# Second graph layer: softmax shares read from PSUM by the message product, transposes of that bank behind it

## The chip, the cores and the metric

One core of a Trainium2 chip runs the whole kernel in one launch. The metric is the device time of a run in microseconds. The kernel before was run three times: 2051.65, 2054.97 and 2058.42 us, median 2054.97. A further, profiled execution took 2052.67 us.

## The reference, cut to what matters

Two graph layers on 3125 nodes with 128 features and 103125 edges sorted by their destination. Only the second layer is touched:

```
kj, vj = k[src] + e, v[src] + e                      # e = edge_attr @ We, 4 heads of 32
alpha = einsum('ehc,ehc->eh', q[dst], kj) / sqrt(32)
ex = exp(alpha - amax[dst])                          # amax: largest alpha of the destination
agg = segment_sum(vj * (ex / denom[dst]), dst)       # denom: segment_sum of ex
out = agg + x @ Wskip + bskip;  then a two-layer MLP with gelu on out
```

The kernel sums `ex * vj` and, with a 33rd column of ones per head, `ex` itself, and divides at the end.

## The kernel before, in words

Edges are cut into visits: 128 edges against one block of 128 nodes. A group is 8 visits, and there are 104 groups. The second layer's loop has 104 slots, written out as 8 slots, a hardware loop over 8 slots, and 8 slots (`slots`, `slot1` of each engine). Each engine has its own program in a fixed order written by hand, and semaphores join them. In slot g:

- GpSimd issues 8 indirect gathers (L753) that bring 128 rows of k and v each into a ring of four groups. The ring's list of rows is refilled by a small VectorE copy (L1143) in the slot that used it.
- VectorE adds the edge part from PSUM to k and v (L1131, L1132), multiplies k with q of the destination (`half`, L1140) and reduces to a score per head (L1146), half a group at a time.
- TensorE fetches q of the destination by one-hot matmuls (`q_half`, L1701), transposes the one-hots of the next group (L1784) and multiplies its edge attributes with We (L1790).
- Six slots later the group's message product and sums follow: VectorE multiplies v by the softmax share of its edge and head (`msg_of`, L1115), TensorE sums the eight visits into PSUM (`sums_of`, L1775), and one slot later VectorE adds that to the node sums (`evac_of`, L1094).

The softmax works on chunks of 32 visits, four slots, with scores turned so that heads and visits lie on partitions. Its steps are spread over the next slots (`stages`): in a slot with s % 4 = 0, TensorE transposes the scores (`scores_t`, L1756). In the next slot VectorE scans for the largest score (`ends_of`, L1061 and L1062), TensorE turns the chunk's ends (`ends_t`), ScalarE copies them, VectorE chains them to the chunk before (`reach_of`), TensorE turns the result into a column (`inlet_t`, L1748) and VectorE forms the differences (`diff_of`, L1083 to L1086). ScalarE takes the exponent. In the slot after, s % 4 = 2, TensorE transposes the exponents back (`ex_t`, L1741), ScalarE copies them from PSUM to SBUF as `share` (`share_of`, L1428), TensorE makes the scale of the sums so far (`scale_t`, L1768 and L1769) and VectorE applies it (`scale_of`, L1105). The products of the next four slots read `share`.

All these small transposes write one PSUM bank, `aside`, of 512 columns: 0 to 127 scores, then exponents, 128 to 383 the ends, and a few columns from 384 for inlet and scale. After the loop the last groups and the last chunk are written out by hand (`msg_last`, `sums_last`), and the final divide and MLP follow.

Of the kernel before, what the change touches and what calls it, by code (L numbers as in the profile page):

```python
# [39 lines left out]
def gnn_kernel(nc, x, src, dst, edge_attr, edge_weight, w_mix, log_scale, filter_w, filter_b,  # L40
# [48 lines left out]
    with ctx:  # L89
# [6 lines left out]
        def sem(name):  # L96
            return ctx.enter_context(nc.semaphore(name))
# [163 lines left out]

        off_row = over(hs, VC * P, i32, fresh=True)[0:1, :]
        peak_f, peak_b, diff, ex_row = (over(hs, P) for _ in range(4))
        share = over(hs, P).rearrange("p (v h) -> p v h", h=H)
        inlet = over(hs, 2)
        gates = over(hs, 2 * 2 * H * (CHUNK + 1)).rearrange("p (k t h v) -> p k t h v", k=2, t=2, h=H)[0:1]
        steps = over(hs, 2 * 2 * CHUNK).rearrange("p (k t v) -> p k t v", k=2, t=2)[0:1]
# [19 lines left out]

        def bank(b):
            return aside[:, :] if b == 7 else acc[:, b * BANK:(b + 1) * BANK]

        def q_bank(u):

# [113 lines left out]
        s_diff = sem("s_diff")  # L406
        s_exp = sem("s_exp")
        s_ext = sem("s_ext")
        s_share = sem("s_share")
        s_scale = sem("s_scale")  # L410
        s_scaled = sem("s_scaled")

# [345 lines left out]
        def _(dve):  # L758
# [320 lines left out]
            def diff_of(c, i, s):  # L1079

                k = (s // 4 + 1) % 2
                dve.wait_ge(s_inlet, c + 1)
                link(V_.tensor_copy(inlet, aside[:, 3 * P:3 * P + 2]), c, 4)  # L1083
# [14 lines left out]
            def scale_of(c, e):  # L1098

                b = first_block(CHUNK * c)  # L1100
                dve.wait_ge(s_scale, c + 1)
                if e is not None:
                    dve.wait_ge(s_evac, 1 + e + 1)
                mine = node_sum[:, bass.ds(b, 1), :].rearrange("p b (h c) -> p (b h) c", h=H)
                V_.scalar_tensor_tensor(mine, aside[:, 3 * P + 4:3 * P + 4 + H].unsqueeze(2).to_broadcast([P, H, CF]), 1.0, mine,  # L1105
                                        ALU.add, ALU.mult).then_inc(s_scaled, 1)
                dve.wait_ge(s_scaled, c + 1)

            def msg_of(n, c, k, p, first=False):

                at = G * (k % 4)
                dve.wait_ge(s_share, c + 1)
                if not first:
                    dve.wait_ge(s_sumd, n - 1)
                V_.tensor_tensor(msg[:, p, :, :].rearrange("p s (h c) -> p (s h) c", h=H),  # L1115
                                 v_ring[:, k, :, :, :].rearrange("p s h c -> p (s h) c"),
                                 share[:, at:at + G, :].rearrange("p v h -> p (v h)").unsqueeze(2).to_broadcast([P, G * H, CF]),
                                 ALU.mult).then_inc(s_msg, 1)

            def slot1(i, s):  # L1120

# [28 lines left out]
                if e is not None:  # L1150
                    evac_of(e)
                if n is not None:
                    msg_of(n, 2 * i + s // 4 - 1 if s % 4 >= 2 else 2 * i + s // 4 - 2, (s + 8 - LAG) % 8, p,
                           first=type(i) is int and i == 0 and s < LAG + 2)
                half(1).then_inc(s_score, 1)
# [7 lines left out]
            def msg_last(n):  # L1163
                msg_of(n, n // 4, n % 8, n % 2)
# [1 line left out]
            msg_last(NG - 6)  # L1166
            evac_of(NG - 7)
            ends_of(LASTC, PAIRS, 1)
            msg_last(NG - 5)
            reach_of(LASTC, PAIRS, 1)  # L1170
            evac_of(NG - 6)
            diff_of(LASTC, PAIRS, 1)
            evac_of(NG - 5)
            scale_of(LASTC, NG - 5)
            msg_last(NG - 4)
            msg_last(NG - 3)
            evac_of(NG - 4)
            msg_last(NG - 2)
# [34 lines left out]
        def _(act):  # L1213
# [176 lines left out]
            def slot1(i, s):  # L1390

                g, n, e, turn, soft, late = stages(i, s)
                p = s % 2
                if soft is not None:
                    tops_of(soft)
                if late is not None:
                    share_of(late, n, type(i) is int and i == 0 and s < LAG + 1)
# [12 lines left out]
                if soft is not None:  # L1410
                    grow_of(soft)
                    exp_of(soft)

            def tops_of(c):

                act.wait_ge(s_endt, c + 1)
                act.sem_inc(s_hop_act, 1)
                for t in range(2):
                    ins = S_.activation(tops[:, t, :, 1 - t:1 - t + CHUNK], aside[0:1, (1 + t) * P:(2 + t) * P].rearrange("p (h v) -> p h v", h=H), ACT.Copy)
                ins.then_inc(s_tops, 1)  # L1420

            def share_of(c, n, first=False):

                act.wait_ge(s_ext, c + 1)
                if not first:
                    act.wait_ge(s_msg, n)
                act.sem_inc(s_hop_act, 1)
                S_.activation(share[:, :, :], aside[:, 0:P].rearrange("p (h v) -> p v h", h=H), ACT.Copy).then_inc(s_share, 1)  # L1428

            def conv_of(n, k, p, first=False):  # L1430

# [37 lines left out]
            grow_of(LASTC)  # L1469
            conv_last(NG - 4)  # L1470
            exp_of(LASTC)
            share_of(LASTC, NG - 4)
            for n in range(NG - 3, NG):
                conv_last(n)

# [32 lines left out]
        def _(pe):  # L1508
# [181 lines left out]
            def slot1(i, s):  # L1690
# [16 lines left out]
                if soft is not None:  # L1707
                    ends_t(soft)
                if late is not None:
                    ex_t(late)  # L1710
                if not (type(i) is int and g + 1 >= NG):
                    ahead_of(g + 1, (s + 1) % 8, 4 * i + (s + 1) // 2)
                if soft is not None:
                    inlet_t(soft)
                q_half(1)
                if turn is not None:
                    scores_t(turn, s // 4 + 1, first and s < 8)
                if n is not None:
                    pe.wait_ge(s_evac, 1 + n)
                    clear_of(4)  # L1720
                    if first and s == LAG:
                        pe.wait_ge(s_offr, 16)
                        pe.wait_ge(s_init, 1)
                    offs = load_offs(G * n)
                    pe.wait_ge(s_conv, n + 1)
                if late is not None:
                    scale_t(late, p)
                if n is not None:
# [2 lines left out]
            def ends_t(c):  # L1731

                pe.wait_ge(s_ends, c + 1)
                pe.sem_inc(s_hop_pe, 1)
                T_.transpose(aside[0:1, P:2 * P], peak_f[:, P - 1:P], ident[:, :])
                T_.transpose(aside[0:1, 2 * P:3 * P], peak_b[:, 0:1], ident[:, :]).then_inc(s_endt, 1)

            def ex_t(c):

                pe.wait_ge(s_exp, c + 1)  # L1740
                T_.transpose(aside[:, 0:P], ex_row, ident[:, :]).then_inc(s_ext, 1)  # L1741

            def inlet_t(c):

                pe.wait_ge(s_inflow, c + 1)
                pe.sem_inc(s_hop_pe, 1)
                for t in range(2):
                    ins = T_.transpose(aside[:, 3 * P + t:3 * P + t + 1], inflow[:, t, :, :].rearrange("p h v -> p (h v)"), ident[0:1, 0:1])  # L1748
                ins.then_inc(s_inlet, 1)

            def scores_t(c, k, first=False):
# [10 lines left out]

            def scale_t(c, p):

                pe.wait_ge(s_share, c + 1)
                pe.wait_ge(s_grow, c + 1)
                scale = aside[:, 3 * P + 4:3 * P + 4 + H]
                T_.matmul(scale, hot1[0:1, p, 0, :], grow, start=True, stop=False)  # L1768
                T_.matmul(scale, hot1[0:1, p, 0, :], negs, start=False, stop=True).then_inc(s_scale, 1)  # L1769

            def sums_of(n, p, offs, banks):

                pe.wait_ge(s_msg, n + 1)
                for m, o in enumerate(offs):
                    ins = T_.matmul(banks[:, bass.ds(o, SLOT)], hot1[:, p, m, :], msg[:, p, m, :], start=False, stop=True, skip_group_check=True)  # L1775
                ins.then_inc(s_sumd, 1)
# [19 lines left out]
            def sums_last(n, scaled=False):  # L1796
# [3 lines left out]
                clear_of(b)  # L1800
                offs = [o + (b - 4) * BANK for o in load_offs(G * n)]
                pe.wait_ge(s_conv, n + 1)
                if scaled:
                    scale_t(LASTC, n % 2)
                sums_of(n, n % 2, offs, acc[:, :])

            scores_t(LASTC, LASTC)
# [67 lines left out]
```

## Time and profile before

| what | value |
|---|---|
| median of three runs | 2054.97 us |
| profiled execution, its own time | 2052.67 us |
| its span | 2050.8 us |
| TensorE matmul / VectorE / ScalarE / GpSimd busy | 86% / 83% / 55% / 43% of the span |
| second layer's edge loop, first to last gather start | 911.6 to 1976.5 us |

Busy time in a profile counts an instruction from its start to its end; time in which an engine stands is put down to what ended it, the releaser. An instruction's row on the timeline gives start, duration, engine, line, operation, what it writes and reads by the program's names (arena, attic and hs are SBUF, acc and aside are PSUM), and in brackets the idle time before it.

### The profile page before, as it was taken

How to read it: one execution, taken by the hardware profiler on the slowest of the kernel's cores; microseconds unless marked ns; L12 is line 12 of the kernel's file. 1: busy time of each engine (PE TensorE's matmuls, PEld its weight loads, DVE VectorE, ACT ScalarE, POOL GpSimd, SP SyncE). 2: the span in 40 equal slices, each digit the busy share in tenths (PEclk: the TensorE clock that was granted, in tenths of full speed). 3: DMA queues.
4: the chain of work that ended last, by engine and by line, in shares of the span. 5: the costliest groups of instructions: out<-in, count | busy, mean ns of one | idle time of the engine just before them, and what ended most of it. 6: DMA issues, size and time to landing. Idle time of an engine off the chain costs nothing.

```text
span 2050.8 us, 45437 instructions
## 1 busy us (share of the span) xinstructions
PE 1756.8 (86%) x12948; PEld 1563.0 (76%) x12949; DVE 1702.2 (83%) x3880; ACT 1132.8 (55%) x2527; POOL 872.2 (43%) x914
## 2 busy tenths in 40 slices
PE   0466999999999999898888888888888888888877
PEld 0366999999999999746776677777777777777765
DVE  7968899999999999423898888888888888888886
ACT  2332565665665665545665555555555555555533
POOL 2342000000000000017777777777777777777740
PEclk6687999999999999875899988888888888888888
DMA  2224111111111111135444444444444444444441
GB/s 81 59 47 27 39 36 36 41 36 36 41 36 36 41 36 36 28 114 151 123 121 118 118 118 118 116 117 118 117 116 118 117 117 118 118 118 117 117 127 43
DMA packets 163816, 172.43 MB, mean 84 GB/s; under 512 B 39150, under 2 KB 133224, under 8 KB 163718
## 3 DMA queue, kind: packets, MB, share of 16 engines
q0 software_dynamic: 42592, 114.12, 19.7%
q1 hardware_dynamic: 117092, 55.48, 11.0%
q10 hardware_dynamic: 4034, 1.84, 0.3%
q14 instruction: 75, 0.61, 0.1%
q8 instruction: 23, 0.38, 0.1%
HBM read 148.60 MB, written 23.52 MB: 84 GB/s over the span
## 4 chain that ended last, share of the span: by engine, by line
POOL 35%; PE 34%; issue 14%; ACT 8%; DVE 6%; DMA 2%; POOLq 0%; ACTq 0%; SPq 0%; DVEq 0%
POOL arena L753 34%; PE acc L1568 13%; PE acc L1548 10%; ACT arena L1281 5%; PE acc L1646 2%; PE aside L1576 2%; DMA attic<-in_edge_attr 1%; ACT arena L1270 1%; PE acc L1558 1%; PE acc L1701 1%; PE acc L1790 1%; PE acc L1775 1%; PE acc L1849 1%; PE acc L1645 1%; DVE attic L845 0%
## 5 line engine op out<-in xcount | busy, mean ns | idle before, releaser
L753 POOL DMA_INDIRECT arena<-kv_d,arena x832 | 811.0, 975 | 986.7 <-DMA kv_d<-arena 731.9
L1568 PE MATMUL acc<-arena 128*128 128x100 f32 x3200 | 396.2, 278 | 36.0 <-DVE arena L913 25.3
L1568 PEld LDWEIGHTS acc<-arena 128*128 128x128 f32 x3200 | 383.6, 196 | 37.6 <-issue 35.5
L913 DVE TENSOR_SCALAR arena<-iotas,arena 128x100 f32<-128x100 f32 x1600 | 409.6, 334 | 0.0
L1270 ACT ACTIVATE arena<-acc 128x400 f32<-128x400 f32 x400 | 179.7, 501 | 314.3 <-PE acc L1568 310.6
L1548 PE MATMUL acc<-hs,arena 128*128 128x128 f32 x2500 | 319.3, 279 | 0.0
L1701 PE MATMUL acc<-tables,arena 128*128 x1664 | 286.6, 327 | 35.3 <-DVE xs L1140 34.3
L1548 PEld LDWEIGHTS acc<-hs,arena 128*128 128x128 f32 x2500 | 300.9, 195 | 0.0
L1790 PE MATMUL acc<-we_s,attic 32*128 32x128 f32 x1664 | 236.3, 287 | 74.4 <-DVE arena L1132 73.6
L907 DVE TENSOR_TENSOR arena<-iotas,tables 128x1024 f32<-128x1024 f32 x200 | 244.8, 1224 | 56.1 <-PE acc L1568 38.9
L1701 PEld LDWEIGHTS acc<-tables,arena 128*128 128x128 f32 x1664 | 250.0, 230 | 50.4 <-issue 41.6
L1775 PEld LDWEIGHTS acc<-attic,xs 128*128 128x128 f32 x1664 | 237.3, 224 | 63.2 <-issue 62.7
L1790 PEld LDWEIGHTS acc<-we_s,attic 32*128 32x128 f32 x1664 | 205.6, 192 | 99.4 <-issue 85.1
L1775 PE MATMUL acc<-attic,xs 128*128 128x132 f32 x1664 | 256.5, 316 | 19.3 <-DVE attic L1115 18.6
L1131 DVE TENSOR_TENSOR arena<-arena,acc 128x512 f32<-128x512 f32 x208 | 142.0, 683 | 141.2 <-DMA arena<-kv_d,arena 135.4
L1281 ACT ACTIVATE arena<-aside 32x256 f32<-32x256 f32 x400 | 250.7, 627 | 13.3 <-PE aside L1576 9.8
L1385 ACT ACTIVATE tables<-iotas,arena 128x128 f32<-128x128 f32 x832 | 254.5, 388 | 3.4
L1455 ACT ACTIVATE arena<-acc 128x1024 f32<-128x1024 bf16 x104 | 106.5, 1024 | 167.1 <-PE acc L1784 128.0
L1140 DVE TENSOR_TENSOR xs<-arena,acc 128x512 f32<-128x512 f32 x208 | 141.8, 681 | 19.8 <-PE acc L1701 18.9
L1094 DVE TENSOR_TENSOR attic<-acc,attic 128x1188 f32 x104 | 145.1, 1395 | 8.2 <-PE acc L1775 5.8
L1146 DVE TENSOR_REDUCE arena<-xs 128x16 f32<-128x512 f32 x208 | 143.1, 688 | 3.6
L1132 DVE TENSOR_TENSOR arena<-arena,acc 128x512 f32<-128x512 f32 x208 | 141.5, 680 | 0.0
(283 smaller groups left out, 1615.8 us busy)
## 6 DMA issues: line engine op xcount, KB each, us to landing
arena<-kv_d,arena POOLq DMA_INDIRECT x832
attic<-attr_d SPq DMA_DIRECT2D x832, 16.0 KB
attic<-in_edge_attr SPq DMA_DIRECT2D x100, 128.0 KB, 2.2
attr_d<-arena SPq DMA_DIRECT2D x100, 128.0 KB
hs<-joint_d SPq DMA_DIRECT2D x260, 0.1 KB
kv_d<-arena SPq DMA_DIRECT2D x6, 512.0 KB, 2.9
x_d<-xs SPq DMA_DIRECT2D x1, 1792.0 KB, 6.8
skip_d<-hs ACTq DMA_DIRECT2D x1, 1792.0 KB, 7.6
```

The costliest lines, as they stand in the source:

```text
L753: pool.indirect_dma_start(out=kv_src[:, k, m, :, :].rearrange("p t f -> p (t f)"), out_offset=None, in_=kv_d, in_offset=bass.IndirectOffse ...
L907: V_.tensor_tensor(low_hot[:, r, :, :], iota.unsqueeze(1).to_broadcast([P, G, P]), low_e[:, bass.ds(VB * u + G * q, G)].unsqueeze(2).to_br ...
L913: ins = V_.tensor_scalar(key_hot[:, r, m, :], iotas[:, 1:KEYS + 1], key_ring[:, k, v:v + 1], wgt_ring[:, k, v:v + 1], ALU.is_equal, ALU.mult)
L1094: V_.tensor_tensor(node_sum[:, bass.ds(b, 3 * SLOTS), :].rearrange("p (r s) n -> p r (s n)", r=3), acc[:, at:at + 3 * BANK].rearrange("p ( ...
L1270: ins = S_.activation(part[:, k, :, at:at + W * HALF].rearrange("p b (v r) -> p v b r", r=W), bank(2 * r + j)[:, 0:HALF * KEYS].rearrange( ...
L1281: ins = S_.activation(attr_t[:, h, :].rearrange("c (t r j) -> c t r j", t=G, j=4)[:, :, :, j], aside[32 * j:32 * j + A, 0:2 * P].rearrange ...
L1385: ins = S_.activation(sq_hot[:, m, :], iota[:, :], ACT.Square, bias=neg_slot[:, k % 2, m:m + 1])
L1548: ins = T_.matmul(bank(4 + k)[:, 0:F], part[:, k, b, :], hs[:, b, :], start=b == 0, stop=b == NB - 1)
L1568: ins = T_.matmul(bank(2 * r + m // HALF)[:, m % HALF * KEYS:(m % HALF + 1) * KEYS], low_hot[:, r, m, :], key_hot[:, r, m, :], start=True, ...
L1701: ins = T_.matmul(bank(3)[:, m * F:(m + 1) * F], hot_t[:, p, HALF * j + m, :], qs[:, bass.ds(b, 1), :].rearrange("p b f -> p (b f)"), star ...
L1775: ins = T_.matmul(banks[:, bass.ds(o, SLOT)], hot1[:, p, m, :], msg[:, p, m, :], start=False, stop=True, skip_group_check=True)
L1790: ins = T_.matmul(bank(1 + j)[:, m * F:(m + 1) * F], attr_g[:, s % 2, HALF * j + m, :], we_s[:, :], start=True, stop=True)
```

## The change

The shares stay in PSUM. `ex_t` writes columns 128 to 255 of `aside`, scores keep 0 to 127, the ends and the few columns share 256 to 511. ScalarE's copy (`share_of`) goes, and the product reads PSUM through a view with heads and visits exchanged. While a product reads the bank, no transpose may write it, which the new waits see to.

```
-        share = over(hs, P).rearrange("p (v h) -> p v h", h=H)
+        ends_row = aside[0:1, 2 * P:4 * P].rearrange("p (t n) -> p t n", t=2)
+        share = aside[:, P:2 * P].rearrange("p (h v) -> p v h", h=H)
+        narrow = aside[:, 2 * P:2 * P + 2 + H]
...
             def msg_of(n, c, k, p, first=False):
-                dve.wait_ge(s_share, c + 1)
+                dve.wait_ge(s_ext, c + 1)
...
-                V_.tensor_tensor(msg[:, p, :, :].rearrange("p s (h c) -> p (s h) c", h=H),
-                                 v_ring[:, k, :, :, :].rearrange("p s h c -> p (s h) c"),
-                                 share[:, at:at + G, :].rearrange("p v h -> p (v h)").unsqueeze(2).to_broadcast([P, G * H, CF]),
-                                 ALU.mult).then_inc(s_msg, 1)
+                V_.tensor_tensor(msg[:, p, :, :].rearrange("p s (h c) -> p s h c", h=H), v_ring[:, k, :, :, :],
+                                 share[:, at:at + G, :].unsqueeze(3).to_broadcast([P, G, H, CF]), ALU.mult).then_inc(s_msg, 1)
...
                 if n is not None:
+                    if soft is not None:
+                        dve.wait_ge(s_inlet, soft + 1)
                     msg_of(n, 2 * i + s // 4 - 1 if s % 4 >= 2 else 2 * i + s // 4 - 2, (s + 8 - LAG) % 8, p,
...
             ends_of(LASTC, PAIRS, 1)
-            msg_last(NG - 5)
             reach_of(LASTC, PAIRS, 1)
             evac_of(NG - 6)
             diff_of(LASTC, PAIRS, 1)
+            msg_last(NG - 5)
+            msg_last(NG - 4)
             evac_of(NG - 5)
             scale_of(LASTC, NG - 5)
-            msg_last(NG - 4)
             msg_last(NG - 3)
...
-            def share_of(c, n, first=False):
-                act.wait_ge(s_ext, c + 1)
-                if not first:
-                    act.wait_ge(s_msg, n)
-                S_.activation(share[:, :, :], aside[:, 0:P].rearrange("p (h v) -> p v h", h=H), ACT.Copy).then_inc(s_share, 1)
...
                 q_half(1)
-                if turn is not None:
-                    scores_t(turn, s // 4 + 1, first and s < 8)
                 if n is not None:
                     pe.wait_ge(s_evac, 1 + n)
                     clear_of(4)
...
                     pe.wait_ge(s_conv, n + 1)
+                    pe.wait_ge(s_msg, n + 1)
+                if turn is not None:
+                    scores_t(turn, s // 4 + 1, first and s < 8)
                 if late is not None:
                     scale_t(late, p)
...
-            def ex_t(c):
+            def ex_t(c, n, first=False):
                 pe.wait_ge(s_exp, c + 1)
-                T_.transpose(aside[:, 0:P], ex_row, ident[:, :]).then_inc(s_ext, 1)
+                if not first:
+                    pe.wait_ge(s_msg, n)
+                T_.transpose(aside[:, P:2 * P], ex_row, ident[:, :]).then_inc(s_ext, 1)
...
             def sums_of(n, p, offs, banks):
-                pe.wait_ge(s_msg, n + 1)
...
             sums_last(NG - 6)
             ends_t(LASTC)
             inlet_t(LASTC)
+            ex_t(LASTC, NG - 4)
             sums_last(NG - 5)
-            ex_t(LASTC)
             sums_last(NG - 4, scaled=True)
```

TensorE in the loop, a slot with s % 4 = 0, after its second half of q (L1701); `aside<-ident,arena` is the score transpose, `acc<-zeros` clears the banks of the sums, `acc<-attic,xs` is the sums. Before:

```order
L1756 MATMUL aside<-ident,arena 128x128 [waits s_scaled,s_score]
L1719 REGISTER_ALU
L1761 MATMUL acc<-zeros 128x396 [waits s_evac]
L1761 MATMUL acc<-zeros 128x396 x2
L496 ISA
L496 TENSOR_LOAD hs
L1775 ISA [waits s_msg,s_conv]
L1775 MATMUL acc<-attic,xs 128x132
```

Now:

```order
L1708 REGISTER_ALU
L1755 MATMUL acc<-zeros 128x396 [waits s_evac]
L1755 MATMUL acc<-zeros 128x396 x2
L498 ISA
L498 TENSOR_LOAD hs
L1747 ISA [waits s_msg,s_conv]
L1750 MATMUL aside<-ident,arena 128x128 [waits s_scaled,s_score]
L1767 ISA
L1767 MATMUL acc<-attic,xs 128x132
```

The score transpose has gone behind the wait for this slot's product (s_msg) and stands directly ahead of the sums. In a slot with s % 4 = 2 the two scale matmuls have their place in the same way.

VectorE after the loop, from the last scan of the last chunk on; `attic<-acc,attic` is the addition of sums to the node sums, `attic<-aside,attic` the scaling, and the product is the row that reads arena. Before:

```order
L1085 SCALAR_TENSOR_TENSOR hs<-arena,hs 128x128 [waits s_link]
L1086 TENSOR_TENSOR hs<-aside,hs 128x128 [waits s_link]
L490 TENSOR_LOAD visit_row
L1094 ISA [waits s_evac,s_sumd]
L1094 TENSOR_TENSOR attic<-acc,attic 128x1188
L490 TENSOR_LOAD visit_row
L1105 ISA [waits s_evac,s_scale]
L1105 SCALAR_TENSOR_TENSOR attic<-aside,attic 128x132
L1115 TENSOR_TENSOR attic<-arena,hs 128x1056 [waits s_sumd,s_share,s_scaled]
L1115 TENSOR_TENSOR attic<-arena,hs 128x1056 [waits s_sumd,s_share]
```

Now:

```order
L1087 SCALAR_TENSOR_TENSOR hs<-arena,hs 128x128 [waits s_link]
L1088 TENSOR_TENSOR hs<-aside,hs 128x128 [waits s_link]
L1117 TENSOR_TENSOR attic<-arena,aside 128x1056 [waits s_sumd,s_ext] x2
L492 TENSOR_LOAD visit_row
L1096 ISA [waits s_evac,s_sumd]
L1096 TENSOR_TENSOR attic<-acc,attic 128x1188
L492 TENSOR_LOAD visit_row
L1107 ISA [waits s_evac,s_scale]
L1107 SCALAR_TENSOR_TENSOR attic<-aside,attic 128x132
L1117 TENSOR_TENSOR attic<-arena,aside 128x1056 [waits s_sumd,s_ext,s_scaled]
```

The products of groups 99 and 100 now follow the difference; before, that of group 99 stood ahead of `reach_of` and that of group 100 after the scaling. On TensorE the exponent transpose has gone from behind the sums of group 99 to ahead of them.

## Rows read from the trace of the kernel before

**Rows 1.** The page, chain that ended last: shares of the span by engine

```profile
POOL 35%; PE 34%; issue 14%; ACT 8%; DVE 6%; DMA 2%; POOLq 0%; ACTq 0%; SPq 0%; DVEq 0%
```

**Rows 2.** The gathers: group (busy us, mean ns, idle), durations (min/median/max ns), idle by cause

```profile
L753 POOL DMA_INDIRECT arena<-kv_d,arena x832 | 811.0, 975 | 986.7 <-DMA kv_d<-arena 731.9
...
L753 POOL DMA_INDIRECT arena<-kv_d,arena x832: 940/946/1885, 911.6 to 1976.5; - x167
...
  issue: 251.4, 825
```

**Rows 3.** Stretch 1056.21 to 1876.85: windows row; VectorE groups (busy, mean ns, idle)

```profile
1056.21:1876.85 820.64, 708.54 (x4920) 603.51 (x4920) 688.50 (x1160) 476.92 (x1062) 625.63 (x641) 0.85 0.42 117
...
L1131 DVE TENSOR_TENSOR arena<-arena,acc 128x512 f32<-128x512 f32 x160 | 109.3, 683 | 122.8 <-DMA arena<-kv_d,arena 122.8
...
L1085 DVE TENSOR_TENSOR_SCAN hs<-arena,hs 128x128 f32<-128x128 f32 x20 | 9.7, 484 | 0.7
```

**Rows 4.** The gathers' group in the stretch 911 to 997 us, before the first product

```profile
L753 POOL DMA_INDIRECT arena<-kv_d,arena x67 | 63.4, 947 | 753.6 <-DMA kv_d<-arena 731.9 <-issue 19.2 <-DVE arena L1143 2.5
```

**Rows 5.** Timeline, GpSimd then VectorE: gathers, products (L1115), copies (L1143); start, duration

```profile
990.83 0.95 POOL L753 DMA_INDIRECT arena<-kv_d,arena  x1 [0.30 <-issue]
...
998.33 1.14 POOL L753 DMA_INDIRECT arena<-kv_d,arena  x1 [0.30 <-issue]
...
1410.29 1.34 POOL L753 DMA_INDIRECT arena<-kv_d,arena  x1 [0.30 <-issue]
...
1975.09 1.11 POOL L753 DMA_INDIRECT arena<-kv_d,arena  x1 [0.30 <-issue]
...
991.54 0.23 DVE L1143 COPY arena<-src_e 128x8 int32<-128x8 int32 x1
...
997.39 1.25 DVE L1115 TENSOR_TENSOR attic<-arena,hs 128x1056 f32<-128x1056 f32 x1
...
1409.57 1.25 DVE L1115 TENSOR_TENSOR attic<-arena,hs 128x1056 f32<-128x1056 f32 x1
...
1411.33 0.30 DVE L1143 COPY arena<-src_e 128x8 int32 x1
...
1974.14 1.25 DVE L1115 TENSOR_TENSOR attic<-arena,hs 128x1056 f32<-128x1056 f32 x1
...
1986.78 0.17 DVE L1143 COPY arena<-src_e 128x8 int32<-128x8 int32 x1
```

**Rows 6.** Timeline of one chunk, slots s % 4 = 0, 1, 2: TensorE and VectorE

```profile
1420.08 1.25 DVE L1115 TENSOR_TENSOR attic<-arena,hs 128x1056 f32<-128x1056 f32 x1
...
1421.57 2.06 PE L1775 MATMUL acc<-attic,xs 128*128 128x132 f32 x16 [0.67 <-DVE attic L1115]
1422.56 0.41 DVE L1061 TENSOR_TENSOR_SCAN hs<-arena,aside 128x128 f32<-128x128 f32 x1
...
1429.16 0.26 PE L1748 MATMUL aside<-ident,hs 1*128 1x1 f32 x2
1432.42 1.31 DVE L1115 TENSOR_TENSOR attic<-arena,hs 128x1056 f32<-128x1056 f32 x1
...
1442.52 0.35 PE L1768 MATMUL aside<-hs,xs 1*128 1x4 f32 x2 [0.18 <-issue]
...
1443.03 2.07 PE L1775 MATMUL acc<-attic,xs 128*128 128x132 f32 x16
1444.06 0.30 DVE L1105 SCALAR_TENSOR_TENSOR attic<-aside,attic 128x132 f32 x1
```

**Rows 7.** Timeline after the last gather: TensorE and VectorE

```profile
1995.50 3.39 PE L1775 MATMUL acc<-attic,xs 128*128 128x132 f32 x16
...
1997.93 0.29 DVE L1086 TENSOR_TENSOR hs<-aside,hs 128x128 f32<-128x128 f32 x1
1998.70 0.48 PE L1741 MATMUL aside<-ident,hs 128*128 128x128 f32 x1
...
2002.38 3.44 PE L1775 MATMUL acc<-attic,xs 128*128 128x132 f32 x16 [1.96 <-DVE attic L1115]
```

More of the change, by code:

```diff
@@ L408, in gnn_kernel @@
         s_ext = sem("s_ext")
-        s_share = sem("s_share")
         s_scale = sem("s_scale")
@@ L1082, in diff_of @@
                 dve.wait_ge(s_inlet, c + 1)
-                link(V_.tensor_copy(inlet, aside[:, 3 * P:3 * P + 2]), c, 4)
+                link(V_.tensor_copy(inlet, narrow[:, 0:2]), c, 4)
                 link(V_.tensor_tensor_scan(peak_f, apart[:, k, 0:P], scores, inlet[:, 0:1], ALU.add, ALU.max), c, 5)
@@ L1104, in scale_of @@
                 mine = node_sum[:, bass.ds(b, 1), :].rearrange("p b (h c) -> p (b h) c", h=H)
-                V_.scalar_tensor_tensor(mine, aside[:, 3 * P + 4:3 * P + 4 + H].unsqueeze(2).to_broadcast([P, H, CF]), 1.0, mine,
+                V_.scalar_tensor_tensor(mine, narrow[:, 2:2 + H].unsqueeze(2).to_broadcast([P, H, CF]), 1.0, mine,
                                         ALU.add, ALU.mult).then_inc(s_scaled, 1)
@@ L1395, in slot1 @@
                     tops_of(soft)
-                if late is not None:
-                    share_of(late, n, type(i) is int and i == 0 and s < LAG + 1)
                 if type(i) is int and i == 0 and s == 2:
@@ L1418, in tops_of @@
                 for t in range(2):
-                    ins = S_.activation(tops[:, t, :, 1 - t:1 - t + CHUNK], aside[0:1, (1 + t) * P:(2 + t) * P].rearrange("p (h v) -> p h v", h=H), ACT.Copy)
+                    ins = S_.activation(tops[:, t, :, 1 - t:1 - t + CHUNK], ends_row[:, t, :].rearrange("p (h v) -> p h v", h=H), ACT.Copy)
                 ins.then_inc(s_tops, 1)
-            def share_of(c, n, first=False):
-                act.wait_ge(s_ext, c + 1)
-                if not first:
-                    act.wait_ge(s_msg, n)
-                act.sem_inc(s_hop_act, 1)
-                S_.activation(share[:, :, :], aside[:, 0:P].rearrange("p (h v) -> p v h", h=H), ACT.Copy).then_inc(s_share, 1)
             def conv_of(n, k, p, first=False):
@@ L1471, in _ @@
             exp_of(LASTC)
-            share_of(LASTC, NG - 4)
             for n in range(NG - 3, NG):
@@ L1709, in slot1 @@
                 if late is not None:
-                    ex_t(late)
+                    ex_t(late, n, first and s < LAG + 1)
                 if not (type(i) is int and g + 1 >= NG):
@@ L1734, in ends_t @@
                 pe.sem_inc(s_hop_pe, 1)
-                T_.transpose(aside[0:1, P:2 * P], peak_f[:, P - 1:P], ident[:, :])
-                T_.transpose(aside[0:1, 2 * P:3 * P], peak_b[:, 0:1], ident[:, :]).then_inc(s_endt, 1)
-            def ex_t(c):
+                T_.transpose(ends_row[:, 0, :], peak_f[:, P - 1:P], ident[:, :])
+                T_.transpose(ends_row[:, 1, :], peak_b[:, 0:1], ident[:, :]).then_inc(s_endt, 1)
+            def ex_t(c, n, first=False):
                 pe.wait_ge(s_exp, c + 1)
-                T_.transpose(aside[:, 0:P], ex_row, ident[:, :]).then_inc(s_ext, 1)
+                if not first:
+                    pe.wait_ge(s_msg, n)
+                T_.transpose(aside[:, P:2 * P], ex_row, ident[:, :]).then_inc(s_ext, 1)
             def inlet_t(c):
@@ L1747, in inlet_t @@
                 for t in range(2):
-                    ins = T_.transpose(aside[:, 3 * P + t:3 * P + t + 1], inflow[:, t, :, :].rearrange("p h v -> p (h v)"), ident[0:1, 0:1])
+                    ins = T_.transpose(narrow[:, t:t + 1], inflow[:, t, :, :].rearrange("p h v -> p (h v)"), ident[0:1, 0:1])
                 ins.then_inc(s_inlet, 1)
@@ L1763, in scale_t @@
             def scale_t(c, p):
-                pe.wait_ge(s_share, c + 1)
                 pe.wait_ge(s_grow, c + 1)
-                scale = aside[:, 3 * P + 4:3 * P + 4 + H]
+                scale = narrow[:, 2:2 + H]
                 T_.matmul(scale, hot1[0:1, p, 0, :], grow, start=True, stop=False)
@@ L1802, in sums_last @@
                 pe.wait_ge(s_conv, n + 1)
+                pe.wait_ge(s_msg, n + 1)
                 if scaled:
@@ L1805, in sums_last @@
                 sums_of(n, n % 2, offs, acc[:, :])
+            pe.wait_ge(s_msg, NG - 5)
             scores_t(LASTC, LASTC)
```

## The prediction

> **What bounds the kernel now.** I read the chain of waits first. GpSimd has the largest share, 35%, with 14% of issue time beside it [rows 1]; from the start of the layer's gathers to the last of them the chain is GpSimd and the gaps between its gathers. The costliest groups then say what that is: 832 indirect gathers (L753), one per 128 edges, 811.0 us busy, 975 ns each on average, and 251.4 us of idle time before 825 of them that ends in "issue", so nothing else that the profile shows held them [rows 2]. Start of the first 911.6 us, start of the last 1976.5 us: the second layer's edge loop lasts as long as GpSimd needs to issue its gathers, 8 per slot, 104 slots.
>
> The steady stretch of 80 slots from 1056.21 to 1876.85 us confirms it from the other side. It lasts 820.64 us, 10.26 us a slot, and VectorE stood idle 122.8 us of it in front of its first add of a slot (L1131) because the gather had not landed [rows 3]. Without that wait VectorE, with all that it waits for on the other engines, would need (820.64 - 122.8) / 80 = 8.72 us a slot. So 1.54 us per slot, 6.2 us per chunk of four slots, is what the change may add to the VectorE-TensorE circuit before that circuit ends the slot instead of GpSimd. What the change must do to gain is to make the gathers quicker, though it touches no line of GpSimd.
>
> **Why it may.** The median gather takes 946 ns and the mean 975 [rows 2], so a part of them is long. Before the first message product, at 997.39, the mean of 67 gathers is 947 ns [rows 4]. On the timeline the long ones, 72 of 832 over 1.05 us, all start while VectorE is in the message product (L1115); the first and the last of them stand in [rows 5], with their products. Take the middle one: the gather starts at 1410.29, the product runs from 1409.57 to 1410.82, the gather lasts 1.34 and ends at 1411.63, 0.81 us after the product. The first one (998.33 + 1.14 = 999.47, product's end 998.64) and the last (1976.20, product's end 1975.39) end 0.83 and 0.81 us after it. I read: a gather that starts during the product does its first step only when the product is over, and then needs 0.81 us more. The product is the loop's large instruction with both inputs in SBUF (arena and hs); the adds and multiplies whose second input is PSUM cover gather starts without stretching them. In the changed kernel the product's second input is PSUM (aside), so it becomes one of these.
>
> **The sum, step by step.**
> 1. Gathers. Unstretched, 832 x 0.946 = 787.1 us; now 811.0 [rows 2]. The gain is **23.9 us** if no gather is stretched any more, and it comes off the end because GpSimd issues without a break. Ends: 0, if the product is not the cause; 832 x (0.975 - 0.947) = 23.3 by the mean of [rows 4] instead of the median. I take 23.9.
> 2. The product itself. Now 1.25 us on 1056 elements [rows 5]. What reading the shares from PSUM costs has a near row: L1105 reads four values per partition from the same bank, each broadcast 33 times as here, and takes 0.30 us for 132 elements [rows 6], no more per element and start than the product's own row gives. I cost it at nothing; the lower bound is 0 as well (no row shows PSUM cheaper than SBUF), the upper bound is in the rivals. VectorE's 1.54 us per slot cover it; if that cover went, it would count 104 times.
> 3. The copy of the shares on ScalarE (L1428) goes, 26 times. ScalarE waits for others in every chunk, so nothing comes off the end; the product now waits for the transpose alone and can only start earlier.
> 4. Moved on TensorE: the score transpose (every fourth slot) and the two scale matmuls stand behind the wait for this slot's product instead of before it. What is queued behind them is this slot's eight sums, which waited for the product anyway. TensorE resumes 0.24 us after the product (product's end 1421.33, sums at 1421.57); a transpose of about 0.27 us there ends near 1421.9, and VectorE's scan that needs it started at 1422.56 [rows 6]. The scale pair took 0.51 us before the sums began (1442.52 to 1443.03); after the product's end of that slot, about 1442.8, it ends near 1443.6, and VectorE's scaling that reads it starts at 1444.06 [rows 6]. Both fit with 0.4 us or more to spare; the sums end 0.3 to 0.5 us later, in front of TensorE's waits for the next slot's adds.
> 5. Added on VectorE: in the chunk's second slot the product waits for the inlet transposes. They run at 1429.16, 0.26 us for both, and the product starts at 1432.42 [rows 6]: three microseconds late already. Cost 0. Behind this wait VectorE would hold the second half of the slot, and TensorE its sums. The wait before the exponent transpose is for the product of the slot before, which precedes in VectorE's order all that TensorE has waited for by then. Cost 0. SP's and GpSimd's queues are not passed by anything.
> 6. After the last gather the order does change the end. Before, the sums of group 99 (1995.50, 3.39 us) ran while VectorE prepared the last softmax, whose last difference ends at 1998.22; the exponent transpose came at 1998.70 (0.48 us), the sums of group 100 at 2002.38 [rows 7]. Now the product of group 99 comes after the difference (1998.22 + 1.25 = 1999.5), the transpose after it (to about 2000.1), then clears (about 0.7), the sums of group 99, 3.4 if they run as before (2004.2), clear and scale (about 1.2), and the sums of group 100 at about 2005.4: at most **3.0 us** later. At the least nothing, if these sums run quicker than in that row. I take 2.0.
>
> Sum: 2052.67 (the profiled execution's own time) - 23.9 + 2.0 = 2030.8. The profiled execution lies 2.3 us under the median of the runs shown, 2054.97, and inside their spread, so by the median it would be 2033.1. I forecast **2032 us**.
>
> **A rule that speaks against it.** By the row, every long gather starts in the product. The Trainium skill, SBUF — State Buffer, section "Who interferes with whom", says that a Vector instruction with two SBUF inputs contends with a GpSimd instruction that reads SBUF, which agrees with the rows; but the same section infers that descriptor generation needs the write interface, which such an instruction does not take, and that copies in a 2-port mode are what stalls it. By that inference step 1 is 0 and the sum 2054.7. The trace speaks for the first half.
>
> **Rivals.**
> - *The copy, not the product.* The long gather ends exactly where the small copy L1143 ends (1411.33 + 0.30 = 1411.63), and that copy stays. Then nothing is gained: 2052.67 + 2.0 = 2054.7. Against it: at 991.54, before any product, a copy meets a gather in flight, the gather takes 0.95 and the copy is the one stretched, to 0.23, ending with the gather at 991.8; alone, after the last gather, the copy takes 0.17 [rows 5]. So the copy waits for the gather. Chance 0.06. This is also the case that the change does not do what I read into it.
> - *Other instructions take the product's place.* With the stretches gone the gathers' starts move against VectorE's work and may fall into its other instructions with two SBUF inputs. The longest is the scan L1085, 484 ns, once per chunk [rows 3]; a start just inside it would cost 0.48 + 0.81 - 0.95 = 0.35 us, 26 times 9 us: 2040. Against it: in the slot of that scan the gathers run free today and keep the same distance from VectorE. Chance 0.10.
> - *Slower: the PSUM read is dear.* If the product with its three-level pattern in PSUM took not one but several times its time, VectorE would end the slot. GpSimd's new pace would be 820.64 / 80 - 23.9 / 104 = 10.03 us a slot, 1.31 above VectorE's 8.72: up to a product of 1.25 + 1.31 = 2.56 us nothing is lost, and from 1.25 + 1.54 = 2.79 on the loop is slower than now. At three times, 3.75 us, a slot is 8.72 + 2.5 = 11.2 us, 1.0 us over today's, and some 90 slots give +90 us: about 2145. Against it the row of L1105. Chance 0.04.
>
> **How the numbers follow.** The forecast has 0.80; the three rivals 0.06, 0.10, 0.04. A measurement of this kernel tells about 0.3%, 6 us, from no change. Faster: 0.80 + 0.10 = 0.90; within 0.3%: 0.06; slower: 0.04. The range goes from the full gain with no cost at the end (2028.7), less the 1.0 by which the lowest run lies under the profiled one, to the second rival plus the 3.4 or so by which runs scatter: 2027 to 2043.
>
> **What would show it.** Right: the gathers' mean near 947 ns with none over 1.05, the last one starting near 1952 instead of 1976.5, the product's row reading aside at 1.25 to 1.30 us, VectorE's wait for gathers in the steady stretch smaller but still over a microsecond per slot, and the stretch from the last gather to the end 0 to 3 us longer. Wrong: long gathers that still end with the copy L1143 (first rival), or with a scan (second), or no wait for gathers left on VectorE and a product of 2.5 us or more (third). Also wrong would be new idle time before the scan that needs the score transpose.

## The result, and the profile after

The changed kernel takes 2026.44 us, the median of four runs (2020.81 to 2029.89); the kernel before takes 2055.31 us, the median of four (2051.65 to 2058.42). The ratio is 0.9863 with a 95% interval of 0.9843 to 0.9883: 1.4% faster, 28.9 us by the medians (24.0 to 32.3 by the interval). Forecast were 2032 us, some 23 us faster, in a range of 2027 to 2043. The sign held; the median lies 5.6 us under the forecast and 0.6 us under the quick end of the range, so the gain came out a little larger than it was priced. The run that was profiled took 2025.74 us, its span is 2023.9.

The chain of the changed kernel still has GpSimd and the issue time beside it as the loop's bound; GpSimd's share is one point lower than in [rows 1]:

```profile
PE 34%; POOL 34%; issue 14%; ACT 8%; DVE 6%; DMA 2%; POOLq 0%; ACTq 0%; SPq 0%; DVEq 0%
```

The gathers by themselves (now L755), to be read against [rows 2]: min, median and max ns, first and last start, then the idle time before them by cause:

```profile
L755 POOL DMA_INDIRECT arena<-kv_d,arena x832: 942/946/1054, 908.0 to 1949.2; - x167
...
  issue: 252.0, 827
  DVE arena L1143: 2.8, 4
who waited for it (us, times):
  DVE arena L1131: 109.1, 67
```

Minimum and median are those of before; the maximum has gone from 1885 to 1054 ns. The group's busy time is 787.3 us, 946 ns each, where it was 811.0 and 975: 23.7 us less. The gaps are the same 252 us. First to last start is 1041.2 us instead of 1064.9, also 23.7 less. So nothing but the long gathers went, and all of it came off the loop.

The steady stretch of 80 slots, against [rows 3]: the windows row (its length, busy time of PE, PEld, DVE, ACT, POOL, then granted clock, DMA share, GB/s), then VectorE's groups in it (busy us, mean ns, idle before):

```profile
1081.56:1881.93 800.37, 698.06 (x4912) 597.62 (x4910) 689.19 (x1160) 471.12 (x1040) 605.32 (x641) 0.86 0.43 120
```

```profile
L1131 DVE TENSOR_TENSOR arena<-arena,acc 128x512 f32<-128x512 f32 x160 | 109.3, 683 | 98.6 <-DMA arena<-kv_d,arena 98.6
...
L1117 DVE TENSOR_TENSOR attic<-arena,aside 128x1056 f32<-128x1056 f32 x80 | 99.6, 1244 | 0.0
L1143 DVE COPY arena<-src_e 128x8 int32 x80 | 14.1, 177 | 0.0
```

A slot takes 800.37 / 80 = 10.00 us, 0.26 less. VectorE still waits 98.6 / 80 = 1.23 us a slot for a gather, so GpSimd still bounds the loop. The product takes 1244 ns from PSUM, no more than from SBUF.

One product and the gather that starts in it, with the list copy behind, on the timeline of the changed kernel (start, duration), as in [rows 5]:

```profile
1407.04 1.25 DVE L1117 TENSOR_TENSOR attic<-arena,aside 128x1056 f32<-128x1056 f32 x1
...
1407.70 0.95 POOL L755 DMA_INDIRECT arena<-kv_d,arena  x1 [0.30 <-issue]
...
1408.80 0.17 DVE L1143 COPY arena<-src_e 128x8 int32 x1
```

The gather starts 0.66 us into the product and takes its plain 0.95 us. 96 of the 832 gathers start during a product and at least 0.13 us before its end, and the longest of these takes under 0.96 us; before, 90 did, and 72 of these took over 1.05 us.

### The profile page after: what moved, and what is told of

Its sections match the earlier page's. It is cut to its first block, busy times and chain, and to the rows that moved or that the text cites. A ratio compares the mean times of both kernels' runs of the same rounds, so it can differ in the third digit from the quotient of the medians.

```text
span 2023.9 us, 45410 instructions
## 1 busy us (share of the span) xinstructions
PE 1738.4 (86%) x12948; PEld 1551.9 (77%) x12949; DVE 1703.5 (84%) x3880; ACT 1125.3 (56%) x2501; POOL 848.4 (42%) x914
## 3 DMA queue, kind: packets, MB, share of 16 engines
q10 hardware_dynamic: 4034, 1.84, 0.3%
## 4 chain that ended last, share of the span: by engine, by line
PE 34%; POOL 34%; issue 14%; ACT 8%; DVE 6%; DMA 2%; POOLq 0%; ACTq 0%; SPq 0%; DVEq 0%
POOL arena L755 34%; PE acc L1559 13%; PE acc L1539 11%; ACT arena L1283 6%; PE acc L1637 2%; PE aside L1567 2%; DMA attic<-in_edge_attr 2%; ACT arena L1272 1%; PE acc L1549 1%; PE acc L1782 1%; PE acc L1692 1%; PE acc L1767 1%; PE acc L1843 1%; DVE attic L847 1%; PE acc L1636 0%
## 5 line engine op out<-in xcount | busy, mean ns | idle before, releaser
L755 POOL DMA_INDIRECT arena<-kv_d,arena x832 | 787.3, 946 | 983.1 <-DMA kv_d<-arena 728.3
L1692 PE MATMUL acc<-tables,arena 128*128 x1664 | 272.7, 315 | 36.1 <-DVE xs L1140 33.7
L1692 PEld LDWEIGHTS acc<-tables,arena 128*128 128x128 f32 x1664 | 238.5, 221 | 52.2 <-issue 43.9
L1140 DVE TENSOR_TENSOR xs<-arena,acc 128x512 f32<-128x512 f32 x208 | 141.9, 682 | 23.9 <-PE acc L1692 22.9
```

The source lines that it names most:

```text
L755: pool.indirect_dma_start(out=kv_src[:, k, m, :, :].rearrange("p t f -> p (t f)"), out_offset=None, in_=kv_d, in_offset=bass.IndirectOffse ...
L1692: ins = T_.matmul(bank(3)[:, m * F:(m + 1) * F], hot_t[:, p, HALF * j + m, :], qs[:, bass.ds(b, 1), :].rearrange("p b f -> p (b f)"), star ...
```

## The experiments

**The theory**: a gather that starts while VectorE works on an instruction with two SBUF inputs does its first step only when that is over; the shares in PSUM take the large product out of that class. **The rival copy**: the long gathers are held by the list copy L1143, which ends when they end. **The rival order**: the gain comes from something else the change does, such as the missing ScalarE work, the new order or the new waits.

### The changed kernel again, five rounds

> The changed kernel once more, on the same chip as the next three. All theories: 0.986 of the kernel before, within 0.004. If the first gather again starts 3 to 4 us earlier than the 911.6 us of the kernel before, that part of the difference belongs to the change; if it scatters by some microseconds, it does not. Gathers 946 ns on average, none over 1.05 us.

Measured: 2026.75 us (2024.67 to 2032.73), ratio 0.9866 (0.9844 to 0.9888) against 2055.93 us of the kernel before. The gathers' group:

```profile
L755 POOL DMA_INDIRECT arena<-kv_d,arena x832 | 787.4, 946 | 982.0 <-DMA kv_d<-arena 727.2 <-issue 251.1 <-DVE arena L1143 3.7
```

The result repeats, and so do the gathers to 0.1 us.

### The shares in SBUF again, everything else as changed

The new order, the new waits and the new columns stay. ScalarE copies the shares to SBUF, and the product reads them there.

```
+        share_s = over(hs, P).rearrange("p (v h) -> p v h", h=H)
...
             def msg_of(n, c, k, p, first=False):
-                dve.wait_ge(s_ext, c + 1)
+                dve.wait_ge(s_share, c + 1)
...
-                                 share[:, at:at + G, :].unsqueeze(3).to_broadcast([P, G, H, CF]), ALU.mult).then_inc(s_msg, 1)
+                                 share_s[:, at:at + G, :].rearrange("p v h -> p (v h)").unsqueeze(2).to_broadcast([P, G * H, CF]),
+                                 ALU.mult).then_inc(s_msg, 1)
...
+            def share_of(c, n, first=False):
...
+                S_.activation(share_s[:, :, :], aside[:, P:2 * P].rearrange("p (h v) -> p v h", h=H), ACT.Copy).then_inc(s_share, 1)
```

> The changed kernel with all its new waits and its new order, but ScalarE copies the shares to SBUF again and the product reads them there. Theory (the product's second SBUF input holds back gathers that start during it): gathers back to 970 to 980 ns on average, some 70 of them over 1.05 us, each ending about 0.82 us after a product, and the time within 5 us of the kernel before. Rival (the gain came from the new order, or from ScalarE's missing copy and the shorter way from exponent to product): for the order, gathers stay near 947 ns and the time near the changed kernel, 2026; for the copy, the time goes up without longer gathers.

Measured: 2054.6 us, ratio 0.9997 (0.9983 to 1.0011). The gathers' group, then one product (L1119 here) with the gather that starts in it:

```profile
L757 POOL DMA_INDIRECT arena<-kv_d,arena x832 | 814.3, 979 | 987.0 <-DMA kv_d<-arena 732.3 <-issue 249.2 <-DVE arena L1147 5.5
```

```profile
1969.21 1.25 DVE L1119 TENSOR_TENSOR attic<-arena,hs 128x1056 f32<-128x1056 f32 x1
...
1969.37 1.91 POOL L757 DMA_INDIRECT arena<-kv_d,arena  x1 [0.30 <-issue]
```

The product ends at 1970.46, the gather at 1971.28, 0.82 us later. 71 gathers are over 1.05 us, and each ends 0.81 to 0.83 us after the product in which it starts. The whole gain is gone with the one input moved back, and with the copy that feeds it. The rival order falls, and the interval bounds what the new order, waits and columns cost or gain together, as far as it shows in a loop that GpSimd bounds: 2055 x (0.9983 - 1) = -3.5 us to 2055 x 0.0011 = +2.3 us.

### The list copy out of reach

The kernel before, with the list copy moved from the middle of the slot to its end.

```
-                    if j:
-                        V_.tensor_copy(src_ring1[:, k, :], src_e[:, bass.ds(G * g + 4 * G, G)]).then_inc(s_src1[k], 1)
...
                 if late is not None:
                     scale_of(late, e)
+                V_.tensor_copy(src_ring1[:, k, :], src_e[:, bass.ds(G * g + 4 * G, G)]).then_inc(s_src1[k], 1)
```

> The kernel before with the small list copy (L1143) moved from the second half to the end of its slot. Theory (product): the gathers that start during a product are as long as before, 970 to 980 ns on average, and end about 0.82 us after the product, now with no copy near them; time within 0.3% of the kernel before. Rival (copy): the long gathers end with the copy wherever it stands, or there are none; if none, 24 us faster.

Measured: 2058.89 us, ratio 1.0015 (0.9996 to 1.0035). The gathers' group, then VectorE and GpSimd around one product late in the loop:

```profile
L753 POOL DMA_INDIRECT arena<-kv_d,arena x832 | 815.6, 980 | 987.6 <-DMA kv_d<-arena 732.1 <-issue 251.7 <-DVE arena L1158 3.8
```

```profile
1971.00 1.25 DVE L1115 TENSOR_TENSOR attic<-arena,hs 128x1056 f32<-128x1056 f32 x1
...
1974.91 0.16 DVE L1158 COPY arena<-src_e 128x8 int32<-128x8 int32 x1
...
1970.32 0.95 POOL L753 DMA_INDIRECT arena<-kv_d,arena  x1 [0.30 <-issue]
1971.57 1.50 POOL L753 DMA_INDIRECT arena<-kv_d,arena  x1 [0.30 <-issue]
```

The long gather ends at 1973.07, again 0.82 us after the product (1972.25), and the copy comes 1.84 us after that. 74 gathers are long in this way. The rival copy falls. The rows show one thing more: the gather begun at 1970.32 overlaps the product by 0.27 us and keeps its 0.95 us; only the one that starts well inside is stretched.

### An extra instruction with two SBUF inputs, and its double with one in PSUM

Both add to the changed kernel one multiplication of 128 x 512 per slot, whose result nothing reads. The two differ in the second input alone.

```
                     if j:
+                        V_.tensor_tensor(extra.rearrange("p (s f) -> p s f", s=HALF), kv_src[:, k, parts[j], 0, :],
+                                         prod[:, 0, :].rearrange("p (s f) -> p s f", s=HALF), ALU.mult)
...
-                                         prod[:, 0, :].rearrange("p (s f) -> p s f", s=HALF), ALU.mult)
+                                         bank(3).rearrange("p (s f) -> p s f", s=HALF), ALU.mult)
```

> The changed kernel with one extra VectorE multiplication per slot, 128x512, both inputs in SBUF, its result unused, ahead of the second half's product with q. Theory: it lasts about 0.68 us, VectorE's own need rises from about 8.7 to 9.3 us a slot and stays under GpSimd's 10.0, but gathers that start during it are held: between 0 and 0.55 us a slot by where the starts fall, 0.12 if they fall evenly, so 5 to 40 us over the changed kernel, all of it in gathers of over 0.95 us that end about 0.82 us after the extra multiplication. Rival (the list copy L1143 holds the gathers): no gather longer, time as the changed kernel.

> The same extra multiplication, but its second input is the bank with q in PSUM. Theory: the same VectorE time, gathers stay at 946 ns, time within 0.3% of the changed kernel. If more VectorE work of any kind costs time here, this one costs as much as the one with both inputs in SBUF, and the theory falls.

Measured: 2041.68 us with two SBUF inputs, ratio 0.9938 (0.9916 to 0.9961); 2031.89 us with one in PSUM, ratio 0.9889 (0.9866 to 0.9912). The gathers' group of the first, then one slot of it on VectorE and GpSimd (the product is L1118, the extra instruction L1142):

```profile
L756 POOL DMA_INDIRECT arena<-kv_d,arena x832 | 796.2, 957 | 989.9 <-DMA kv_d<-arena 731.9 <-issue 250.1 <-DVE arena L1147 7.9
```

```profile
1428.52 1.24 DVE L1118 TENSOR_TENSOR attic<-arena,aside 128x1056 f32<-128x1056 f32 x1
1429.68 0.68 DVE L1142 TENSOR_TENSOR hs<-arena,xs 128x512 f32<-128x512 f32 x1
...
1428.54 0.95 POOL L756 DMA_INDIRECT arena<-kv_d,arena  x1 [0.30 <-issue]
1429.79 1.40 POOL L756 DMA_INDIRECT arena<-kv_d,arena  x1 [0.30 <-issue]
```

and the gathers' group of the second:

```profile
L756 POOL DMA_INDIRECT arena<-kv_d,arena x832 | 787.4, 946 | 987.2 <-DMA kv_d<-arena 728.5 <-issue 250.3 <-DVE arena L1147 8.4
```

In one slot of the first kernel both cases stand side by side: the gather that starts in the PSUM product takes 0.95 us, the next one starts in the extra instruction and ends at 1431.19, 0.83 us after it (1430.36). All 23 gathers over 1.05 us of this kernel start in the extra instruction. With the same instruction on PSUM, 65 gathers start in it and none of them takes over 0.95 us; the one gather over 1.05 us there (1.12) starts in a scan of `reach_of`, whose inputs both lie in SBUF. The gathers' busy time differs by 8.8 us, the runs by 9.8. So the rule holds for another place and size, and the place of the second input is what decides.

The kernel with the PSUM double lies some 5 us over the changed one, with overlapping intervals; its gathers waited 8.4 us for the list copy, where those of the changed kernel waited 2.8 and 3.7. That fits VectorE's longer slot and is no stretch. The kernel with two SBUF inputs lies 14.9 us over the changed one, inside the 5 to 40 expected, but not all of it in long gathers, as was expected: some 5 us are those of its double.

### Half the gathers, before and changed

Every second gather is left out of both kernels, so half the rows of k and v that the loop adds to are not fetched. GpSimd no longer bounds the loop, and what the new waits cost would be in the open.

```
-                    for m in range(G):
+                    for m in range(0, G, 2):
...
-                dve.wait_ge(s_gath1[k], 16 * G * (2 * i + s // 4) + 16 * G)
+                dve.wait_ge(s_gath1[k], 16 * HALF * (2 * i + s // 4) + 16 * HALF)
```

> The kernel before with every second gather left out (the rows of the odd visits are whatever stands in the ring), so that GpSimd needs only about 5 us a slot and the circuit of VectorE and TensorE sets the pace. Theory: 8.6 to 8.9 us a slot, about 1.5 us less per slot than before, so some 120 to 160 us faster than the kernel before.

> The changed kernel with every second gather left out in the same way. It shows what the new waits and the product from PSUM cost once GpSimd covers nothing. Theory: the same pace as the kernel before with half its gathers, within 0.1 us a slot, 10 us in all. Rival (the new waits cost time that the gathers now hide): 0.3 us a slot or more, 30 us or more slower than that kernel.

Measured: 1934.99 us (1907.82 to 1937.13) from the kernel before, 1923.93 us (1915.98 to 1934.37) from the changed one. These totals scatter by up to 29 us within one kernel, so their difference of 11 us says nothing. The first is some 120 us faster than the kernel before, the low edge of what was expected. The pace can be read. The windows row of the first:

```profile
1056.00:1800.00 744.00, 677.08 (x5177) 592.51 (x5178) 724.62 (x1225) 503.15 (x1119) 319.85 (x337) 0.92 0.28 77
```

and of the second:

```profile
1056.00:1800.00 744.00, 678.08 (x5168) 598.27 (x5167) 722.16 (x1219) 494.77 (x1093) 319.97 (x337) 0.91 0.28 77
```

337 gathers, four a slot, are 84.25 slots in 744 us: 8.83 us a slot in both. VectorE is busy for 97% of it. From the first to the last gather start the two profiles do differ, 906.7 against 923.6 us, the changed kernel the longer; 10.6 us of that lie in the first four slots, while TensorE's granted clock from 900 to 956 us was 0.70 in the first profile and 0.50 in the second. These two profiles are the quickest run of the first kernel and the slowest of the second. So the new waits and the new places of the transposes cost nothing that shows in the steady pace even without GpSimd's cover, and 8.83 us is where the loop would stand if the gathers were half as many.

### Two more profiles of each kernel

> The kernel before, one more profile, to see how far the part ahead of the first gather and the part behind the last one scatter from run to run. Theory (the change acts on the loop and a little on the end): first gather somewhere between 905 and 914 us whatever the kernel, first to last gather start 1064 to 1066 us, last gather start to the end of the span 72 to 75 us. Rival (something of the change also shortens the part ahead of the loop): first gather above 911 us here and below 909 in both profiles of the changed kernel.

> The changed kernel, one more profile for the same comparison. Theory: first gather anywhere between 905 and 914 us, first to last gather start 1041 to 1042 us, last gather start to the end of the span 74 to 78 us. Rival: first gather below 909 us.

> The kernel before once more, with the same numbers from both theories as the first run of this set has for it.

> The changed kernel once more, with the same numbers from both theories as the second run of this set has for it.

They are to tell whether 23.7 us is the size of the gain or that of one pair. The gathers' groups of the two further profiles of the kernel before:

```profile
L753 POOL DMA_INDIRECT arena<-kv_d,arena x832 | 816.3, 981 | 985.4 <-DMA kv_d<-arena 730.6 <-issue 250.8 <-DVE arena L1143 4.0
```

```profile
L753 POOL DMA_INDIRECT arena<-kv_d,arena x832 | 811.2, 975 | 981.7 <-DMA kv_d<-arena 726.9 <-issue 251.5 <-DVE arena L1143 3.4
```

and of the changed kernel:

```profile
L755 POOL DMA_INDIRECT arena<-kv_d,arena x832 | 787.6, 947 | 985.6 <-DMA kv_d<-arena 730.7 <-issue 251.7 <-DVE arena L1143 3.2
```

```profile
L755 POOL DMA_INDIRECT arena<-kv_d,arena x832 | 787.3, 946 | 977.1 <-DMA kv_d<-arena 723.9 <-issue 252.3 <-DVE arena L1143 0.9
```

All seven profiles, cut at the first and the last gather start (us):

| kernel | up to the first gather | first to last | from the last to the end | span |
|---|---|---|---|---|
| before | 911.6 | 1064.9 | 74.3 | 2050.8 |
| before, second | 908.9 | 1070.2 | 72.7 | 2051.8 |
| before, third | 905.1 | 1065.1 | 74.7 | 2044.9 |
| changed | 908.0 | 1041.2 | 74.7 | 2023.9 |
| changed, five rounds | 906.3 | 1041.3 | 77.3 | 2024.9 |
| changed, second | 910.1 | 1041.5 | 74.3 | 2025.9 |
| changed, third | 902.3 | 1039.5 | 75.8 | 2017.6 |

The means differ by -1.9 us ahead of the loop, -25.9 in it and +1.6 behind it. Ahead of the loop the change touches nothing, and the two kernels overlap there (905.1 to 911.6, and 902.3 to 910.1). In the loop they never do: 1064.9 to 1070.2 before, 1039.5 to 1041.5 now. Three values lie outside what was expected of them, the first gather at 902.3 and the loops of 1070.2 and 1039.5 us: the scatter is wider than was thought. The rival, a shorter part ahead of the loop, falls with the 908.9 and 910.1. The gathers' excess in the kernel before is 24 to 29 us from one execution to another (811.0 to 816.3 against 787.3), since it hangs on how many gathers start in a product and how early in it.

## Why the prediction was right, point by point

1. **Gathers, -23.9 us.** Right in mechanism, and some 2 us too small in size. The busy time fell to the forecast 787 us. The last start came at 1949.2 where some 1952 was forecast, because the loop began 3.6 us earlier in that execution. The term's base was one execution of the kernel before, and its excess of 23.7 is the smallest of three; over the profiles the loop gained 25.9. Those 2 us alone would have put the median inside the range. The spans differ by 26.1 in the mean; that the medians of the runs differ by 28.9 is within the interval, and no profile shows where the rest would lie.
2. **The product from PSUM, 0.** Right: 1244 ns in the steady stretch against 1.25 us in [rows 5]. VectorE, without its wait, needs (800.37 - 98.6) / 80 = 8.77 us a slot where 8.72 was read, and the half-gather kernels ran at 8.83, so the rival that a dear PSUM read ends the slot had no footing.
3. **ScalarE's copy gone, 0.** Consistent: with a copy of its own back in place, the other parts together stay within -3.5 to +2.3 us. It was not measured alone.
4. **Score transpose and scale behind the product, 0.** Right. The same chunk places as in [rows 6], in the changed kernel, TensorE and VectorE:

```profile
1408.65 0.45 PE L1750 MATMUL aside<-ident,arena 128*128 128x128 f32 x1 [0.18 <-issue]
...
1409.52 0.41 DVE L1063 TENSOR_TENSOR_SCAN hs<-arena,aside 128x128 f32<-128x128 f32 x1
...
1415.70 0.25 PE L1742 MATMUL aside<-ident,hs 1*128 1x1 f32 x2
...
1418.96 1.24 DVE L1117 TENSOR_TENSOR attic<-arena,aside 128x1056 f32<-128x1056 f32 x1
...
1429.56 0.36 PE L1762 MATMUL aside<-hs,xs 1*128 1x4 f32 x2
...
1430.53 0.29 DVE L1107 SCALAR_TENSOR_TENSOR attic<-aside,attic 128x132 f32 x1
```

   The transpose ends at 1409.10 and the scan starts at 1409.52; the scale ends at 1429.92 and its reader starts at 1430.53: 0.42 and 0.61 us to spare, forecast was 0.4 or more. No idle time stands before either, here or in the other chunks of the steady stretch.
5. **Inlet wait on VectorE, 0.** Right: the inlet transposes end at 1415.95 and the product starts at 1418.96, three microseconds later.
6. **The end, +2.0 (0 to 3.0).** Near in the mean, +1.6, with 0.4 in the first pair of profiles; the single values overlap (72.7 to 74.7 before, 74.3 to 77.3 now), so part of the agreement is luck. The way there differs from the sum. After the last gather in the changed kernel, to be read against [rows 7]:

```profile
1969.64 0.29 DVE L1088 TENSOR_TENSOR hs<-aside,hs 128x128 f32<-128x128 f32 x1
1969.85 1.24 DVE L1117 TENSOR_TENSOR attic<-arena,aside 128x1056 f32<-128x1056 f32 x1
...
1971.24 0.45 PE L1735 MATMUL aside<-ident,hs 128*128 128x128 f32 x1 [4.70 <-DVE attic L1117]
...
1972.47 3.51 PE L1767 MATMUL acc<-attic,xs 128*128 128x132 f32 x16
...
1976.95 2.07 PE L1767 MATMUL acc<-attic,xs 128*128 128x132 f32 x16
```

   From the end of the difference to the sums of group 100 it was 4.16 us (1998.22 to 2002.38) and is 7.02 (1969.93 to 1976.95): 2.9 later, the upper end that the sum gave. But these sums then take 2.07 us instead of 3.44, which gives back 1.4. The windows rows of the changed kernel for the sums of groups 99 and 100 show TensorE's granted clock (the third figure from the end) in them:

```profile
1972.40:1976.00 3.60, 3.60 (x19) 3.52 (x19) 0.58 (x1) 0.00 (x0) 0.00 (x0) 0.55 0.37 101
1976.90:1979.10 2.20, 2.20 (x20) 2.10 (x20) 1.96 (x3) 0.27 (x1) 0.00 (x0) 1.00 0.00 0
```

   and that of the kernel before for the sums of group 100:

```profile
2002.30:2005.90 3.60, 3.52 (x17) 3.32 (x18) 1.10 (x1) 0.00 (x0) 0.00 (x0) 0.58 0.03 7
```

   In the changed kernel the sums of group 99 run at little over half, near the lower level of 1.2 GHz, after 4.70 us in which TensorE waited; those of group 100 follow almost without a gap and run at the full 2.4 GHz. Before, an idle stretch of 1.96 us stood between the two, and the second ran at 0.58 too. The sum priced the sums of group 99 right (3.51 against 3.4) and did not see that joining the two groups pays back half. Nor did it have that the way from the last gather's start to the end of the difference is 1.0 us shorter in this profile (20.7 against 21.7 us); 2.9 - 1.4 - 1.0 leaves the 0.4 measured to within rounding. Why that way is shorter stays open.

The rivals: the copy fell with the third experiment, and its other sign too, since the list copy now takes 177 ns on average in the steady stretch, where it stood at 0.30 us in [rows 5]; it had been waiting for the gathers. The scan did not take the product's place: the longest gathers of the four profiles of the changed kernel take 1.05, 1.05, 1.06 and 1.09 us. They start in the small steps of `reach_of`, whose inputs lie in SBUF, and gathers that start there are some 0.7 to 1.0 us over their 946 ns in all, where the rival had 9. The PSUM read was not dear.

On the rule of the Trainium skill, SBUF — State Buffer, section "Who interferes with whom": that a Vector instruction with two SBUF inputs contends with a GpSimd instruction that reads SBUF agrees with the runs, 814.3 against 787.3 us of gathers with one input moved. The section's inference that such an instruction would leave descriptor generation alone does not hold for these indirect gathers: the extra instruction with two SBUF inputs added 8.8 us to them, its double on PSUM none.

## What to carry to other kernels

Where GpSimd's indirect gathers bound a loop, compare their median with their mean; a gap between the two (946 and 975 ns here) says that something stretches a few. Then look on the timeline for the VectorE instruction in which the long ones start, and if both its inputs are in SBUF, put one in PSUM where it fits, after working out that VectorE has the slack (1.5 us a slot here) and that the new waits on the PSUM bank land in it. Take the size of such a gain from several profiles, since what is stretched depends on how the two engines happen to stand to each other.

## What was unexpected of the hardware

The stretch hangs on the gather's start: a gather begun 0.68 us before a product keeps its 0.95 us while the two overlap, and one begun inside it, from 0.1 us after its start to 0.13 us before its end, ends 0.81 to 0.83 us after it, however early it started. 0.946 - 0.82 = 0.13 us, so it looks as if only something in about the first eighth of a gather had to wait; what that is no row shows. Whichever is first there wins: the 16 gathers of the kernel before that start in the first 0.03 us of a product keep their 0.95 us, and it is the product that takes about 1.3 us instead of 1.25. One of them, in the product of [rows 6] that starts at 1432.42 and takes 1.31 us:

```profile
1432.44 0.94 POOL L753 DMA_INDIRECT arena<-kv_d,arena  x1 [0.30 <-issue]
```

Behind GpSimd's 10.00 us a slot the next bound is close: with half the gathers the loop runs at 8.83, so up to 1.17 us a slot, 104 x 1.17 = 122 us as an estimate from those two paces, would be had if each gather fetched more rows and took no longer to issue. That was not tried.
